# Placement matmuls with constant waits, and the pair weights computed in the expert loop

**Trace summary.** The page is one execution under the profiler, slowest core; times in us unless marked ns, Lnnn a source line. Parts: engine busy times, 40 slices in busy tenths (PEclk is TensorE's granted clock), DMA queues, the critical chain, the costliest instruction groups (busy, mean ns, idle before and its releaser), DMA issues. The chain is left out here.

```text
span 3411.2 us, 58405 instructions
## 1 busy us (share of the span) xinstructions
PE 2832.3 (83%) x16839; PEld 1057.5 (31%) x16840; DVE 927.4 (27%) x2768; ACT 2318.1 (68%) x2818; POOL 665.6 (20%) x810
## 2 busy tenths in 40 slices
PE   4489974494999999999999999999999764899753
PEld 4178742251111111111111111111111261687422
DVE  5844434552010100101010101010000158444344
ACT  1544420144999999999999999999999614344200
POOL 0255556403000000000000000000000012555564
PEclk9999987697999999999999999999999865899877
DMA  6145452423001001001010010010000220454523
GB/s 187 60 134 155 150 117 83 126 74 64 3 4 22 4 3 22 4 3 23 2 23 3 4 22 4 3 21 4 2 4 3 78 76 0 122 156 150 119 88 113
DMA packets 130575, 190.74 MB, mean 56 GB/s; under 512 B 21280, under 2 KB 102176, under 8 KB 128800
## 3 DMA queue, kind: packets, MB, share of 16 engines
q1 hardware_dynamic: 98528, 108.64, 11.5%
q0 software_dynamic: 27648, 75.53, 8.6%
q10 hardware_dynamic: 4224, 4.19, 0.4%
HBM read 116.59 MB, written 71.70 MB: 55 GB/s over the span
## 5 line engine op out<-in xcount | busy, mean ns | idle before, releaser
L1328 ACT ACTIVATE probs<-psS 128x1536 f32<-128x1536 f32 (+1 forms) x1376 | 1851.7, 1452 | 10.2 <-PE psS L1280 6.2
L1300 PE MATMUL psO<-probs,values 128*32 128x512 f32 x8192 | 1095.7, 607 | 0.4 <-ACT probs L1328 0.4
L1280 PE MATMUL psS<-RA 51*128 51x512 f16 x4096 | 825.0, 384 | 115.9 <-ACT probs L1328 87.9
L1280 PEld LDWEIGHTS psS<-RA 51*128 51x128 f16 x4096 | 151.5, 93 | 1145.4 <-ACT probs L1328 1110.7
L1350 DVE COPY sums<-psO 128x512 f32<-128x512 f32 x32 | 22.1, 691 | 1689.4 <-PE psO L1300 1689.4
L1390 POOL TENSOR_TENSOR RA<-RA,pbias 128x1024 f32<-128x1024 f32 x8 | 18.7, 2354 | 1895.1 <-DMA RA<-x_d 1895.1
L574 POOL DMA_INDIRECT xg<-xn_d,index x320 | 304.9, 953 | 223.3 <-issue 194.8
L599 PE MATMUL psH<-WE,xgt 128*128 x1280 | 340.7, 389 | 2.3 <-DVE xgt L626 2.3
L1300 PEld LDWEIGHTS psO<-probs,values 128*32 128x32 f32 x8192 | 161.6, 108 | 437.7 <-issue 424.8
L701 POOL DMA_INDIRECT Y<-pair_d,pair_slot x256 | 244.4, 955 | 161.1 <-issue 76.7
L646 ACT ACTIVATE gate<-psH 128x128 f32<-128x128 f32 x320 | 88.7, 277 | 243.3 <-PE psH L599 222.1
(11 more groups left out here) (209 smaller groups left out, 1930.8 us busy)
## 6 DMA issues: line engine op xcount, KB each, us to landing
pair_d<-ob SPq DMA_DIRECT2D x320, 128.0 KB
RA<-part_d SPq DMA_DIRECT2D x96, 128.0 KB
xn_d<-xn SPq DMA_DIRECT2D x64, 128.0 KB, 1.7
part_d<-parts SPq DMA_DIRECT2D x32, 256.0 KB, 2.5
xg<-xn_d,index POOLq DMA_INDIRECT x320
RA<-in_x SPq DMA_DIRECT2D x8, 512.0 KB, 8.7
WE<-in_W SPq DMA_DIRECT2D x1, 4096.0 KB, 23.5
Y<-pair_d,pair_slot POOLq DMA_INDIRECT x256
```

What stands on the lines that cost most here:

```text
L1280: last = pe.matmul(psS[m % 2][:, (u - first[m]) * BLK:(u - first[m] + 1) * BLK], K[r][rows, kt * P:(kt + 1) * P], Q[r][rows, at:at + BLK], ...
L1300: last = pe.matmul(psO[q % 2][32 * j:32 * (j + 1), :], values[:, r, j % 2, kt, :], probs[:, m % RING, at:at + BLK], start=(kt == 0), stop= ...
L1328: act.activation(probs[:, m % RING, 0:n], psS[m % 2][:, 0:n], ACT.Exp, scale=SCALE).then_inc(sem("exped"), 1)
```

**Timings so far.**

| what | value |
|---|---|
| time, median of 3 runs | 3411.94 us (3411.02 to 3414.95) |
| the profiled execution's own time | 3412.96 us |
| its span in the trace | 3411.2 us |
| granted TensorE clock, mean of the span | 0.931 |
| busy: TensorE, ScalarE, VectorE, GpSimd | 2832.3, 2318.1, 927.4, 665.6 us |
| pair weights, line 533 (256 instructions) | 44.9 us busy, 244 ns each |
| placement matmuls, line 433 (256) | 72.1 us busy, 292 ns each |
| expert matmuls up, line 599 (1280) | 340.7 us busy, 389 ns each |

**Reference program.**

```python
scores = softmax(xf @ Wg)                      # 4096 x 32
weights, indices = top_k(scores, 4)
for e in range(32):                            # C = 4 * 16384 // 32 tokens at most
    pos = nonzero(pair_expert == e, size=C)
    tok, w = pair_token[pos], pair_weight[pos]
    out = (silu(xf[tok] @ W1[e]) * (xf[tok] @ W3[e])) @ W2[e] * w[:, None]
    y = y.at[tok].add(out)
return y + swiglu_shared(xf)
```

**Change tried.** On TensorE the placement loop of 16 rounds with waits on register values becomes 128 matmuls written out with constant waits, and the semaphore increment ahead of each (`carried`) is gone. The loops of DVE, ACT and POOL that feed it stay. The 128 instructions per layer that worked out `pair_weight` after the placement are gone from `route`. Their inputs (`A2`, `TW`, `slot8`) now live on into `experts`, padded from 32 to 39 token tiles, and each of the 39 rounds of DVE's expert loop works out the four weights of one token tile in three instructions of 128 by 128 elements, one after each of the first three steps of a round.

```diff
+NW = (NJ - 4) // 4
 ...
-def skewed(eng, count, unroll, step):
+def skewed(eng, count, unroll, step, beside=None):
 ...
     with eng.Fori(0, rounds) as i:
         for u in range(unroll):
             inside(i, u)
+            if beside is not None:
+                beside(i, u)
 ...
 # route, GpSimd
+                pool.memset(A2[:, NT:, :], 0.0)
+                pool.memset(TW[:, NT:, :], 0.0)
+                pool.memset(slot8[:, NT:, :], 0.0)
 ...
 # route, TensorE
-                with pe.Fori(0, NT // 2) as i:
-                    for w in range(2):
-                        for k in range(TOPK):
-                            b = w * TOPK + k
-                            pe.wait_ge(sem("onehot"), i * (2 * TOPK) + (b + 1))
-                            if k == 0:
-                                pe.wait_ge(sem("row_onehot"), i * 2 + (w + 2))
-                            elif k >= TOPK // 2:
-                                pe.wait_ge(sem("act_onehot"), i * TOPK + (w * (TOPK // 2) + k + TOPK // 2 + 1))
-                            carried(pe, sem("seen_pe"))
-                            pe.matmul(psI[:, 0:NJ], at_row[:, b, :], at_tile[:, b, :],
-                                      start=False, stop=False, skip_group_check=True).then_inc(sem("placed"), 1)
+                for t in range(NT):
+                    for k in range(TOPK):
+                        b = t % 2 * TOPK + k
+                        pe.wait_ge(sem("onehot"), t * TOPK + (k + 1))
+                        if k == 0:
+                            pe.wait_ge(sem("row_onehot"), t + 2)
+                        elif k >= TOPK // 2:
+                            pe.wait_ge(sem("act_onehot"), t * (TOPK // 2) + (k - TOPK // 2) + 1 + TOPK)
+                        pe.matmul(psI[:, 0:NJ], at_row[:, b, :], at_tile[:, b, :],
+                                  start=False, stop=False, skip_group_check=True).then_inc(sem("placed"), 1)
 ...
 # route, VectorE, after its one-hot tiles
-                for k in range(TOPK):
-                    for t in range(NT):
-                        mark(v.scalar_tensor_tensor(A1[:, t, :], A2[:, t, :], slot8[:, t, k:k + 1], TW[:, t, :],
-                                                    ALU.is_equal, ALU.mult, accum_out=pair_weight[:, t, k:k + 1]))
-                    join()
 ...
 # experts, VectorE
+                def weigh(i, u):
+                    one = [P, TOPK, E]
+                    key, weight = (ap[:, bass.ds(i, 1), :].to_broadcast(one) for ap in (slot_key, slot_weight))
+                    if u == 0:
+                        v.tensor_tensor(match[:, 0, :, :], key,
+                                        slot8[:, bass.ds(i, 1), 0:TOPK].rearrange("p a k -> p (a k)").unsqueeze(2).to_broadcast(one),
+                                        ALU.is_equal).then_inc(sem("matched"), 1)
+                    elif u == 1:
+                        v.wait_ge(sem("matched"), i + 1)
+                        v.tensor_tensor(match[:, 1, :, :], match[:, 0, :, :], weight, ALU.mult).then_inc(sem("weighted"), 1)
+                    elif u == 2:
+                        v.wait_ge(sem("weighted"), i + 1)
+                        v.tensor_reduce(pair_weight[:, bass.ds(i, 1), :].rearrange("p a k -> p (a k)"), match[:, 1, :, :], AX, ALU.add)\
+                         .then_inc(sem("summed"), 1)
+                    else:
+                        v.wait_ge(sem("summed"), i + 1)
 ...
-                skewed(v, NJ, U, step)
+                skewed(v, NJ, U, step, weigh)
```

More of the change, by code:

```diff
@@ L224, in ffn, with route @@
         pair_slot = sb(f"pair_slot{L}", [P, NT, TOPK], I32, keep)
-        pair_weight = sb(f"pair_weight{L}", [P, NT, TOPK], F32, keep)
-        route(nc, a, L, sem, sb, pb, X, XNT, WE, env, ident, xn_d, slot_token, tile_expert, pair_slot, pair_weight)
-        experts(nc, L, sem, sb, pb, WE, ident, xn_d, pair_d, slot_token, tile_expert, env)
+        pair_weight = sb(f"pair_weight{L}", [P, NW, TOPK], F32, keep)
+        with ExitStack() as late:
+            slot_key = sb(f"slot_key{L}", [P, NW, E], F32, late)
+            slot_weight = sb(f"slot_weight{L}", [P, NW, E], F32, late)
+            slot8 = sb(f"slot8{L}", [P, NW, 8], F32, late)
+            route(nc, a, L, sem, sb, pb, X, XNT, WE, env, ident, xn_d, slot_token, tile_expert, pair_slot,
+                  slot_key, slot_weight, slot8)
+            experts(nc, L, sem, sb, pb, WE, ident, xn_d, pair_d, slot_token, tile_expert,
+                    slot_key, slot_weight, slot8, pair_weight, env)
         combine(nc, a, L, sem, sb, pb, X, XNT, pair_d, pair_slot, pair_weight, env)
-def route(nc, a, L, sem, sb, pb, X, XNT, WE, env, ident, xn_d, slot_token, tile_expert, pair_slot, pair_weight):
+def route(nc, a, L, sem, sb, pb, X, XNT, WE, env, ident, xn_d, slot_token, tile_expert, pair_slot,
+          A2, TW, slot8):
     U = 4
@@ L242, in route @@
         A1 = sb(f"A1{L}", [P, NT, E], F32, c)
-        A2 = sb(f"A2{L}", [P, NT, E], F32, c)
-        TW = sb(f"TW{L}", [P, NT, E], F32, c)
         M = sb(f"M{L}", [P, NT, E], BF16, c)
@@ L247, in route @@
         top8 = sb(f"top8{L}", [P, NT, 8], F32, c)
-        slot8 = sb(f"slot8{L}", [P, NT, 8], F32, c)
         row1 = sb(f"row1{L}", [P, NT], F32, c)
@@ L496, in _ @@
                 link(v.tensor_tensor(A1[:, :, :], A1[:, :, :], M[:, :, :], ALU.mult))
[L497 to L500, removed]
+                mark(v.scalar_tensor_tensor(TW[:, 0:NT, :], SC[:, :, :], 0.5, A1[:, :, :], ALU.mult, ALU.mult))
+                link(v.tensor_tensor(A2[:, 0:NT, :], by_tile(psR[:, :]), base[:, :].unsqueeze(1).to_broadcast([P, NT, E]), ALU.add))
+                link(v.tensor_scalar(A2[:, 0:NT, :], A2[:, 0:NT, :], -1.0, BIG, ALU.mult, ALU.add))
+                link(v.tensor_tensor(A2[:, 0:NT, :], A2[:, 0:NT, :], A1[:, :, :], ALU.mult))
                 for t in range(NT):
@@ L503, in _ @@
                 join()
-                link(v.tensor_scalar(pv[:, :, :], slot8[:, :, 0:TOPK], 0.0, None, ALU.is_gt))
-                link(v.tensor_scalar(pf[:, :, :], slot8[:, :, 0:TOPK], -1.0, BIG, ALU.mult, ALU.add))
+                link(v.tensor_scalar(pv[:, :, :], slot8[:, 0:NT, 0:TOPK], 0.0, None, ALU.is_gt))
+                link(v.tensor_scalar(pf[:, :, :], slot8[:, 0:NT, 0:TOPK], -1.0, BIG, ALU.mult, ALU.add))
                 link(v.tensor_tensor(pf[:, :, :], pf[:, :, :], pv[:, :, :], ALU.mult))
@@ L540, in _, with experts @@
                 link(v.tensor_copy(slot_token[:, 0:NJ], tok_f[:, :]))
-def experts(nc, L, sem, sb, pb, WE, ident, xn_d, pair_d, slot_token, tile_expert, env):
+def experts(nc, L, sem, sb, pb, WE, ident, xn_d, pair_d, slot_token, tile_expert,
+            slot_key, slot_weight, slot8, pair_weight, env):
     U = 4
@@ L555, in experts @@
         ob = sb(f"ob{L}", [P, U, D], F32, c)
+        match = sb(f"match{L}", [P, 2, TOPK, E], F32, c)
         psX = [pb(f"psX{i}_{L}", [P, D], F32, c) for i in range(2)]
```

**Outcome.** The edit saved 1.7% of the run time.

The kernel with the change took 3356.17 us (median of 4 runs, 3348.94 to 3362.18) against 3411.97 us before: 55.8 us less, a ratio of 0.9834 with a 95% interval of 0.9814 to 0.9855. The forecast was 3355 us, with a range of 3345 to 3372. The execution that was profiled took 3362.18 us, so its trace shows 6 us more than the median.

What follows compares the result with a forecast made beforehand. Placement paced by TensorE, then pair weights on DVE, stood one behind the other between routing and experts. 8 and 22 us a layer make 60 in all; 3412 less 60 plus 3 is 3355 us, range 3345 to 3372.

Steps and rivals of the forecast that it cites:

- The pair weights: Behind the placement in each layer, DVE busy 23.54 of 24 us; all but a 2 us tail saved, 22 us a layer.
- The placement: TensorE's round of 8 placements falls from 3.10 us to ACT's 2.53; 14 of 16 rounds save, 8 us a layer.
- register waits and semaphore increments together: In TensorE's placement loop, their cost was read as setting the 3.10 us round; constant waits should bring it below 2.53 us.
- The additions in the expert loop: DVE additions of 0.3 to 0.5 us in three steps of four fit its idle time; 3 us allowed in all.
- The way to a slower kernel: DVE's 234 additions go wholly into the expert step, costing 117 us, for 3469 us; slower by over 0.2%: chance 0.02.
- The saving of 60 us: Placement and pair weights, between routing and experts: together 30 us a layer, 60 us in both layers.

**Why the prediction was right.**

**The main cause.** 57.1 us came out of the two routing stages by the traces, 55.8 us by the times. 39.9 us of it is DVE work, the pair weights, that ran alone between the placement and the experts (20 us in each layer) and now runs in DVE's idle time in the expert loop; some 17 us is the placement, whose pace TensorE's own issue had set. With the weights moved alone the kernel took 39.2 us less than before, with the placement written out alone 12.8 us less.

**The pair weights: right, slightly too large.** The forecast took 22 us a layer, from a stretch of 24 us with a tail of 2 us that stays; it was 20. The term was mis-sized in its tail. From the end of DVE's last one-hot tile to the first instruction of the expert stage the kernel before took 24.0 us; with the weights moved alone 4.1 and 4.0 us remain, and not 2 (3.4 with the whole change). The reason is that TensorE's placement matmuls had run on to 154.1 us while DVE had begun the weights at 151.2, so the first 3 us of them had been hidden.

**The placement: right in its limit, near in its size.** The forecast read from DVE's wait for a placement matmul that TensorE set the pace of 3.10 us a round, and that ACT's 2.53 us would be next. The round became 2.53 us, with ACT busy 39.89 of 40.70 us. From the first one-hot tile to the end of the closing matmul the kernel before had needed 50.9 and 48.3 us, and the kernel with the change needs 41.1 and 41.0. So the saving was 9.8 us in the first layer and 7.3 us in the second, where 8 were forecast for each, and the two misses nearly cancel. Two readings behind the 8 were off. That the first two of 16 rounds ran at 2.53 us already held for ACT, which was filling buffers; TensorE, which ends the placement, took 3.11 and 3.19 us for its first two. And the 3.10 us, read in the first layer, was taken for both: in the second the old loop made a round in 2.92 to 2.96 us. Why it was quicker there isn't shown.

**What in the loop was slow: only half told.** The forecast put it down to register waits and semaphore increments together. The runs take that apart. With the increments deleted from the loop and all else in it kept, the routing was as short as with the full change (135.2 and 125.0 us, 3358.31 us in time). With the increments kept and the loop written out with constant waits, it was as short too (135.2 and 125.0 us). With twice as many matmuls in a turn of the loop, 8 of them took 2.78 us in the first layer instead of 3.10. So no one part is the cause: the turns of the loop (0.65 us each in the first layer, 0.38 in the second) and the increments add up, and it was enough to take away the increments, or the loop with its register waits, so that TensorE came down to ACT's 2.53 us; half of the turns alone wasn't. The register waits were never taken away without the loop, so their own share isn't shown. Nor is what each part costs beyond 2.53 us, as the excess hides behind ACT. The Trainium skill, in "Perfetto Trace Analysis", section "Sequencer Loop", states that engine instructions are pushed into a queue while control instructions are executed by the sequencer itself; this case's traces agree, as the idle time before a weight load in the old loop is named issue (26.7 us in 42) and nearly goes away in the written-out code (1.7 us in 35), which has fewer such instructions.

**The additions in the expert loop: free.** The forecast allowed 3 us. The three instructions are busy 66.4 us in all (22.5, 22.2 and 21.7), and with them left out the kernel took 3363.13 us, no less than the 3356.17 with them (0.9842 and 0.9834 of the kernels before beside them); the expert stages, from the first index copy to the start of the last ACT copy, took 283.4 and 287.7 us without and 282.5 and 286.7 with. The way to a slower kernel, 0.5 us for each addition, did not come about: TensorE sets the step, 1.63 us where nothing disturbs it, and the copy that an addition precedes still ends 1.0 us before its matmuls.

**That the sum hit to 1 us is partly luck.** The saving of 60 us and the 3 us given back were really 57.1 and 0. And the trace of the change, from an execution at 3362 us, shows some 8 us lost outside the routing (in the first layer's combine stage, the attention, and the second layer's experts) against the one trace of before. Not all executions have that: in the kernel whose placement loop merely lacked the increments, the whole trace is 59.7 us shorter, of which 57.1 are the routing and 1.8 the start. Losses of this kind are there also with the weights left where they were, or left out, so they aren't due to the additions. From the last ACT copy of the first layer's experts to the attention's first statistics instruction it took 202.4 us before and 206.6 with the change, but 202.4 to 202.8 in three other kernels that have the additions. The second layer's expert stage, to its last ACT copy, took 282.7 us in the trace of before and 284.8 to 287.7 in those of all seven others, also of the one with the old expert loop. What makes either longer stays open.

**What to carry to other kernels.**

Look for the stretch in which one engine works while all others wait at a barrier, and ask which of its results the next stage really needs: work that only a later stage reads can be spread over a loop that another engine bounds, if each piece is shorter than the slack of the instruction behind it. When an engine's idle time is called issue and its producers wait for free buffers, as TensorE's here (26.7 of 42 us), suspect that the engine's own control instructions set the pace; count those per useful instruction, and take out the cheapest to remove first, here a semaphore increment in one line, until the next engine is the limit. Beyond that point nothing more is gained: written-out code of 128 matmuls per layer brought no more than deleting the increments from the loop.

**What the runs showed of the hardware.**

- A turn of TensorE's loop, with waits on register values and an increment before each matmul, cost 0.65 us in the first layer (6.20 against 5.55 us for 16 matmuls) and 0.38 us in the second (5.88 against 5.50); within a turn matmuls followed each other at 0.25 to 0.38 us, where written-out ones with increments did four in 0.89 us and without in 0.85.
- Increments that are free in written-out code decided the pace in a loop with register waits. I had expected them to be free in both.
- The old weights came one every 0.17 us, 128 instructions on 32 elements a layer, which the trace records as two each, the operation and a read of its accumulator. The new ones are recorded at 0.28 us for 128 elements, and 117 of them a layer raise DVE's busy time in the expert stage by 19 to 21 us. Over the whole program DVE is busy 913.6 us, against 927.4 before: the gain is in where the work runs. The Trainium skill, "Vector Engine (DVE) Microarchitecture Reference", section 5.2, gives about 75 ns per instruction and 1.04 ns per column; by that an estimate for the old pair of records, with its 32 columns (33 ns), is 2 x 75 + 33 = 183 ns, and the measured 0.17 us is near it.
- TensorE's granted clock made no difference to the new placement: it was at its upper level of 2.4 GHz (1.00) in the first layer's and at the lower, 1.2 GHz (0.50), in the second's, and the new placement took 41.1 and 41.0 us. The old one had the same two clocks, and its rounds were the shorter ones at the lower (2.92 to 2.96 us against 3.10), so a lower clock isn't what had made it slow.
